# Input transfers of an attention and expert kernel regrouped on one queue, with fewer warming products

## The edit

The 384 KB transfer `front` (both weights and the first half of the input) on SyncE's queue and the 256 KB transfer `x` (the second half) on ScalarE's queue are replaced by four transfers on SyncE's queue: the first half of `x` (256 KB), the weights `w_kq` (128 KB), the second half of `x` (256 KB), and then the table as before (329 KB). The expert weights are still issued when the table has landed. The warming products ahead of the first transposes become 13, 6 by the constant and 7 of the plan. Three of the plan's landing times change.

```diff
-WARM_START = 17
+WARM_START = 6
...
-FRONT = {"w_k": DIM, "w_q": DIM, "xt": KB * DIM}
...
-ARRIVE = {("front", 0): 5.8, ("table", 0): 7.2, ("x", 1): 7.0, ("experts", 0): 11.6}
+ARRIVE = {("front", 0): 5.8, ("table", 0): 7.4, ("x", 1): 7.2, ("experts", 0): 12.0}
...
-        front_f = sb("front_f", [P, sum(FRONT.values())])
+        w_kq_f = sb("w_kq_f", [P, 2 * DIM])
...
-        x_sb = sb("x_sb", [P, KB * P])
+        x_sb = sb("x_sb", [P, HALVES, KB, P])
...
-        front_in, x_in, table_in, expert_in = (sem(n) for n in ("front_in", "x_in", "table_in", "expert_in"))
+        x_in = [sem("x_in_0"), sem("x_in_1")]
+        w_in, table_in, expert_in = (sem(n) for n in ("w_in", "table_in", "expert_in"))
...
         def need_xt(eng, half):
-            until(eng, x_in if half else front_in, 16)
+            until(eng, x_in[half], 16)
...
         @block.sync
         def _(sp):
-            sp.dma_start(front_f[:], front).then_inc(front_in, 16)
+            half_x = x.rearrange("p (h k t) -> p h k t", h=HALVES, k=KB)
+            sp.dma_start(x_sb[:, 0], half_x[:, 0]).then_inc(x_in[0], 16)
+            sp.dma_start(w_kq_f[:], w_kq).then_inc(w_in, 16)
+            sp.dma_start(x_sb[:, 1], half_x[:, 1]).then_inc(x_in[1], 16)
             sp.dma_start(table_f[:], table).then_inc(table_in, 16)
             sp.wait_ge(table_in, 16)
             sp.dma_start(expert_f[:], experts).then_inc(expert_in, 16)
...
         @block.scalar
         def _(act):
             a_ = nc.scalar
-            act.dma_start(x_sb[:], x).then_inc(x_in, 16)
             act.wait_ge(scratch_set, 1)
             a_.activation(scratch[:, 1:2], scratch[:, 0:1], ACT.Exp)
...
             def mean(e):
                 pe.wait_ge(evens_set, 1)
-                pe.wait_ge(front_in, 16)
-                mm(ps[:, bank(*e), 0:2 * DIM], evens[:], front_f[:, 0:2 * DIM], start=True, stop=True).then_inc(done[signal(e)], 1)
+                pe.wait_ge(w_in, 16)
+                mm(ps[:, bank(*e), 0:2 * DIM], evens[:], w_kq_f[:], start=True, stop=True).then_inc(done[signal(e)], 1)
```

More of the change, by code:

```diff
@@ L435, with build_program @@
 COUNT = counts()
-def build_program(nc, front, x, table, experts, out):
+def build_program(nc, w_kq, x, table, experts, out):
     ctx = ExitStack()
@@ L557, in banks @@
             return slice(PLACE[name][0], PLACE[name][1] + 1)
-        def x_turned(h):
-            tile = x_sb[:] if h else columns(front_f, FRONT, "xt")
-            return tile.rearrange("p (b d) -> p b d", d=P)
         def tokens(b):
-            return x_turned(b // KB)[:, b % KB, :]
+            return x_sb[:, b // KB, b % KB]
         def need_xt(eng, half):
-            until(eng, x_in if half else front_in, 16)
+            until(eng, x_in[half], 16)
         def tall(s):
@@ L772, in residual @@
                     need_xt(pool, h)
-                    last = g.tensor_tensor(xtb[:, KB * h:KB * h + KB], x_turned(h)[:, :, 0:Q],
+                    last = g.tensor_tensor(xtb[:, KB * h:KB * h + KB], x_sb[:, h, :, 0:Q],
                                            b_col[:, :, None].to_broadcast((P, KB, Q)), ALU.add)
@@ L939, in centred @@
                 dve.wait_ge(*of("mean", 0))
-                dve.wait_ge(front_in, 16)
-                v.tensor_tensor(w_c[:], front_f[:, 0:2 * DIM], ps[:, bank("mean", 0), 0:2 * DIM], ALU.subtract).then_inc(done[signal(e)], 1)
+                dve.wait_ge(w_in, 16)
+                v.tensor_tensor(w_c[:], w_kq_f[:], ps[:, bank("mean", 0), 0:2 * DIM], ALU.subtract).then_inc(done[signal(e)], 1)
             def statistics(e):
@@ L1487 @@
     b_q = np.repeat(np.concatenate(by_query(np.asarray(L0_attn_bq)[None])), Q, axis=0)
+    w_kq = np.ascontiguousarray(np.concatenate([by_key(t(L0_attn_Wk))] + list(by_query(t(L0_attn_Wq))), axis=1))
     tables = [b_k, b_q], [t(L0_attn_Wv), t(L0_attn_Wo), np.asarray(L0_attn_Wo), np.asarray(L0_attn_bv).reshape(DIM, 1),
@@ L1500 @@
             turned = both.transpose(2, 0, 1).reshape(DIM, -1)
-            half = KB * P
-            front = side_by_side([by_key(t(L0_attn_Wk)), np.concatenate(by_query(t(L0_attn_Wq)), axis=1), turned[:, :half]], FRONT)
-            in_maps.append({"front": front, "x": np.ascontiguousarray(turned[:, half:]),
-                            "table": side_by_side(tables[0] + masks(s) + tables[1], TABLE), "experts": experts})
+            in_maps.append({"w_kq": w_kq, "x": np.ascontiguousarray(turned), "table": side_by_side(tables[0] + masks(s) + tables[1], TABLE),
+                            "experts": experts})
     nc = bacc.Bacc("TRN2", target_bir_lowering=False, num_devices=CORES)
```

## What the kernel has to compute

```python
def reference(x, Wq, bq, Wk, bk, Wv, bv, Wo, bo, gate_w, w_gate, w_up, w_down):
    # x: (4, 1024, 128) float32
    x = x + attention(layernorm(x))     # 16 heads of 8, causal, scale 8 ** -0.5
    x = x + experts(layernorm(x))
    return x

# attention: q, k, v = h @ W.T + b; softmax(mask(q @ k.T * scale)) @ v @ Wo.T + bo
# experts:   logits = h @ gate_w.T; e = argmax(logits); rw = sigmoid(max(logits))
#            xs = rw * h; out = (xs @ w_up[e].T * silu(xs @ w_gate[e].T)) @ w_down[e].T
#            8 experts, inner width 64, one expert for each token
```

## The kernel as it stood

| | before |
|---|---|
| time, median of 3 runs | 106.5 us (106.01 to 127.27) |
| profiled execution, its own time | 105.23 us |
| span of its slowest core | 103.1 us |
| spans of the 8 cores | 102.1 to 103.1 us |
| granted clock, all cores | 1.000 |
| busy share of TensorE, VectorE, ScalarE, GpSimd | 93%, 70%, 58%, 23% |

### Its profile

How to read it: one execution, slowest core, us unless ns; L and a number is a source line. 1 busy time by engine, 2 the same in 40 slices (tenths; PEclk the granted TensorE clock), 3 DMA queues, 4 the chain that set the end, 5 groups by cost and what they waited for, 6 DMA issues and landing times.

```text
span 103.1 us, 4176 instructions; the slowest of 8 cores (102.1 to 103.1 us)
## 1 busy us (share of the span) xinstructions
PE 95.5 (93%) x1807; PEld 64.7 (63%) x1807; DVE 72.0 (70%) x155; ACT 59.4 (58%) x138; POOL 23.6 (23%) x59
## 2 busy tenths in 40 slices
PE   5989999789789999999999999999999999899990
PEld 3769997555345645543355485677688677688790
DVE  5138699999997999999988535695863510465751
ACT  5001077663239788789696997923594978224110
POOL 7506708999211001000100103002000100303000
PEclk9999999999999999999999999999999999999999
DMA  1937200079999500200040100001000100000001
GB/s 13 240 132 198 114 0 3 0 143 105 186 198 194 104 6 6 54 6 0 6 51 0 32 0 6 0 6 25 0 6 9 48 3 6 0 6 0 0 0 51
DMA packets 12098, 5.06 MB, mean 49 GB/s; under 512 B 11184, under 2 KB 11568, under 8 KB 12080
## 3 DMA queue, kind: packets, MB, share of 16 engines
q1 hardware_dynamic: 11936, 4.53, 24.3%
q10 hardware_dynamic: 144, 0.26, 0.8%
HBM read 1.78 MB, written 0.26 MB: 20 GB/s over the span
## 4 chain that ended last, share of the span: by engine, by line
PE 64%; DVE 21%; DMA 5%; POOL 4%; issue 3%; ACT 1%; POOLq 0%; DVEq 0%
PE ps L1326 17%; PE ps L1295 10%; DVE low_top L1050 9%; PE ps L1412 8%; PE ps L1266 8%; DMA front_f<-front 5%; PE ps L1424 4%; DVE top_p L1048 2%; POOL rstd L710 2%; PE ps L1159 2%; PE ps L1353 2%; PE ps L1305 2%; PE ps L1405 2%; DVE tok L1008 1%; PE ps L1390 1%
## 5 line engine op out<-in xcount | busy, mean ns | idle before, releaser
L887 ACT ACTIVATE prob<-ps 128x512 f32<-128x512 f32 (+2 forms) x80 | 39.7, 567 | 7.8 <-PE ps L1295 4.8
L1048 DVE TENSOR_REDUCE top_p<-ps 128x2 f32<-128x1024 f32 (+3 forms) x32 | 31.2, 1020 | 6.9 <-PE ps L1266 4.7
L1326 PE MATMUL ps<-prob,v_all 128*9 128x128 f32 (+3 forms) x480 | 22.8, 295 | 0.2 <-DVE sums L1039 0.2
L1266 PE MATMUL ps<-rows 48*64 48x512 bf16 (+3 forms) x192 | 16.1, 340 | 2.0 <-DVE low_top L1050 1.1
L1295 PE MATMUL ps<-rows_m,rows 50*64 50x128 bf16 (+3 forms) x480 | 16.1, 232 | 0.4
L1159 PE MATMUL ps<-still 128*128 128x256 bf16 x89 | 13.4, 305 | 1.2 <-DVE still L931 1.2
L1295 PEld LDWEIGHTS ps<-rows_m,rows 50*64 50x64 bf16 x480 | 9.4, 106 | 8.0 <-ACT prob L887 3.1
L1326 PEld LDWEIGHTS ps<-prob,v_all 128*9 128x9 f32 x480 | 9.3, 89 | 5.9 <-issue 1.4
L790 POOL CAST tok<-low_top 128x8 bf16<-128x8 f32 (+1 forms) x10 | 2.1, 212 | 43.9 <-DVE low_top L1058 39.1
L1050 DVE TENSOR_REDUCE low_top<-ps 128x2 f32<-128x256 f32 (+3 forms) x16 | 11.9, 817 | 0.0
L1159 PEld LDWEIGHTS ps<-still 128*128 128x128 bf16 x89 | 9.4, 110 | 3.7 <-DVE still L931 1.2
(11 more groups left out here) (125 smaller groups left out, 125.8 us busy)
## 6 DMA issues: line engine op xcount, KB each, us to landing
expert_f<-experts SPq DMA_DIRECT2D x1, 768.0 KB, 5.1
front_f<-front SPq DMA_DIRECT2D x1, 384.0 KB, 5.5
table_f<-table SPq DMA_DIRECT2D x1, 329.0 KB, 6.0
x_sb<-x ACTq DMA_DIRECT2D x1, 256.0 KB, 5.7
out<-y SPq DMA_DIRECT2D x1, 128.0 KB, 1.7
out<-y SPq DMA_DIRECT2D x2, 64.0 KB, 1.6
rows<-tok SPq DMA_TRANSPOSE x6, 4.7
rows_m<-tok SPq DMA_TRANSPOSE x4, 2.7
```

The source lines that it names most:

```text
L887: a_.activation(prob[:, i % NB, r, 0:2 * cols], ps[:, PLACE["load", i][r], 0:2 * cols], ACT.Exp, scale=SCALE).then_inc(done[signal(e)], 1)
L1048: v.tensor_reduce(top_p[:, n, :, j, a], scores, AX.X, ALU.max).then_inc(done[signal(e)], 1)
L1266: last = mm(ps[half:half + Q, to[r], 0:keys], query_rows(held, n)[:, j, half:half + Q], key_rows(held, u, KB * a, keys // P)[:, :, s, :], ...
L1326: last = mm(ps[32 * g:32 * g + VCOLS, BANK_V, q0:q0 + cols], v_all[:, j, u * GH + g, :], prob[:, i % NB, r, at + s * cols:at + (s + 1) * c ...
```

## Expected

In the head TensorE's queue order sets the pace, then VectorE. Scaling of the keys 0.3 to 0.8 us earlier was to save 0.6 us of 106.5 us; forecast 106.0 us, range 104.8 to 107.3 us (8 in 10).

## Measured

Run time went up by 1.9%.

The kernel after takes 108.61 us (median of 4 runs, 107.79 to 109.47), the kernel before 106.46 us; the ratio is 1.0194, with a 95% interval of 1.0123 to 1.0265. It is slower by 1.9%, and the forecast was 106.0 us.

What follows compares the result with a forecast made beforehand.

Steps and rivals of the forecast that it cites:

- Clock: Head: with 13 warming products the clock has not risen when transposes start; some doubled transposes cost nothing, as VectorE paces them.
- the strongest way to a slower kernel: TensorE at 1.2 GHz through preparation and both key projections, about 2.7 us doubled, 108.8 us; slower by over 2%: 0.07.
- the sum: Head: preparation and keys gain 0 to 0.5 us, second root earlier; scaling of keys starts 0.3 to 0.8 us earlier.
- Arrivals: Head transfers: first 256 KB land near 4.6 us, first transposes about 1.6 us earlier; table lands at 7.2 to 7.8 us.
- Gain: Scaling of the keys starts 0.3 to 0.8 us earlier; VectorE, full behind it, passes on most, 0.6 us of 106.5 us.
- GpSimd's second root: Head: VectorE sat idle 0.54 us for it at 12.52 us; GpSimd gets to it earlier after the change.

## Looking back

### Why the prediction was wrong

**The main cause.** The loss of 1.9% comes from the 11 warming products taken away, through TensorE's clock. With the warming alone shortened the kernel took 108.13 us, a ratio of 1.0197; with the transfers alone changed it took 106.54 us, 1.0027, which is no measurable difference; and with the whole change and 8 products on zeros in the two waits behind it took 106.35 us, 1.002. On four of eight cores of the profiled execution TensorE was still at 1.2 GHz when it ran out of work at 5.9 us, and it stayed there through the preparation of the weights, the first key projection and part of the second: 8 key products took 2.05 us there and 1.14 us on the others. Those cores ended at 106.0 to 106.2 us, the others at 102.6 to 103.0 us, and the time is that of the slowest. The three other executions in the ratio left no trace. Their slowest cores (105.7 to 106.8 us) had a mean granted clock of 0.968, and as the trace's entries for the clock begin with its first rise, it must have been low again at some time behind that; with the waits filled no core of the nine executions in the ratio was below 0.982. That speaks for the same waits as the cause, but where in the kernel this loss fell is not shown.

**Clock: the mechanism named, the chance missed.** The prediction described exactly this as the strongest way to a slower kernel, at 108.8 us, and 108.6 us was measured; but it gave it 0.07 and left 108.6 us outside its range (104.8 to 107.3 us). The step that failed is the tacit one that the clock would rise soon after the warming, so that only some transposes ran at half rate, which VectorE hides; the sum held nothing for the clock. Measured, the low clock cost 2.62 us on a late core of the profiled execution. That the price of 108.8 us came so near is in part luck. It stood for a clock that stays low through both key projections, at 2.7 us; by the rows of that core this would have cost about 3.5 us (0.77 for the preparation and twice 1.36 for the keys, an estimate), and the clock rose in the second. The prediction argued from the rows of one core. The trace of before had the warning on all eight, in the time that the same 24 products took:

```profile
core 5 of [0, 1, 2, 3, 4, 5, 6, 7], span 102.1 us
...
1.25 4.13 PE L1159 MATMUL ps<-still 128*128 128x256 bf16 x24 [1.25 <-DVE still L931]
```

```profile
core 4 of [0, 1, 2, 3, 4, 5, 6, 7], span 103.0 us
...
1.25 4.99 PE L1159 MATMUL ps<-still 128*128 128x256 bf16 x24 [1.25 <-DVE still L931]
```

At the slow rate 24 products take about 5.3 us (13 take 2.96 us, and each further one 256 columns at 1.2 GHz, 0.213 us); each at the fast rate saves 0.107 us. So about 11 were fast on core 5 and about 3 on core 4: the clock rose near 4.0 us on the one and near 5.7 us on the other. The trace's clock entries begin at 4.02 and 5.79 us. The moment differs by 1.8 us from core to core under the same work, and the time of eight cores is set by the unluckiest. Thirteen products end at 4.0 us, when the luckiest core has just risen. The Trainium skill, TensorE: Matmul & The Clock Gate, Part 1, says that the number of slow matmuls at a kernel's start varies from run to run, as the monitor behind the gate doesn't start with the kernel; the trace agrees, as far as the eight cores of one execution can show it, with 4.13 to 4.99 us for the same 24 products.

**Arrivals: the table right, the first half too late.** The prediction put the first half's landing near 4.6 us and the first transposes 1.6 us earlier. It had landed by 4.0 us, when the warming ended, and the transposes started 2.4 us earlier than on the slowest core of before. The 202 GB/s behind that estimate are what the core moved over both queues in one stretch; the stretches behind it, up to 6.4 us, had 198 to 339 GB/s. It put the table at 7.2 to 7.8 us; it landed at 7.1 to 7.8 us. It said that the preparation, and the keys behind it, stand behind the table in TensorE's order, so that the early first half is worth little; that held on the four early cores, where TensorE waited 0.5 to 0.9 us for the table at 7.16 to 7.32 us.

**Gain: oversized.** The prediction expected VectorE's scaling of the keys 0.3 to 0.8 us earlier, as GpSimd's second root, for which VectorE had waited 0.54 us, would be early, and 0.6 us of that at the end. On the early cores the first part held: the scaling started at 11.57 to 11.74 us, against 12.52 us on the slowest core of before, and it waited 0.28 us for the key products in place of the root. The step that failed is that VectorE passes it on. A later row of VectorE, the scaling of the queries, waits, by way of ScalarE, for TensorE's chain from the table on. First the slowest core of before, then core 0 of after:

```profile
14.72 0.42 DVE L971 TENSOR_TENSOR kq<-ps,rq 128x256 f32<-128x256 f32 x1
```

```profile
14.08 0.42 DVE L968 TENSOR_TENSOR kq<-ps,rq 128x256 f32<-128x256 f32 x1 [0.20 <-ACT rq L818]
```

From there to the end another 0.2 to 0.5 us went on three of the four early cores to a wait for the transposes of the maxima by DMA; core 3 of after has, in its waits,

```profile
PE ps L1292 <- DMA rows_m<-tok: 0.3, 1, 0.3
```

and no core of before has such a wait. The slowest of the four early cores ended at 103.0 us, the slowest core of before at 103.1 us. With the clock problem taken away by filled waits the ratio is 1.002, by the longer warming 1.0027: no gain is left. One reason is the table. Its landing moves from 5.6 to 7.2 us over the cores to 7.1 to 7.8 us, when it goes as the fourth transfer of one queue, issued at 2.18 us in place of 1.25 us. The key products behind it started at 7.53 to 8.76 us over the cores of before, at 7.87 to 8.63 us with the transfers alone changed and at 8.10 to 9.10 us with the waits filled, so the slowest core won 0.1 us or lost 0.3 us there. The Trainium skill, DMA: Bandwidth & Descriptors, "Issuing engines are not separate DMA queues", says that transfers issued from several engines run on the same 16 DMA engines, and that issuing from several saves only the sequencers' time to issue. The trace agrees as far as it goes: the table's issue came 0.93 us later. How much of its later landing is that and how much its place behind the other bytes was not measured apart.

### What to carry to other kernels

Products that only keep TensorE warm are part of the critical path's insurance: count them by the core whose clock rises last, read from the duration of equal products on every core, and not by when the first input lands. The input that arrived earlier was worth nothing here, as a later input in the engine's fixed order did not, and the engine then stood idle before its clock had risen. When the spans of the cores differ by 3 us, compare an early and a late core row by row; a mean or the slowest core alone hides that it is a matter of chance per core.

### What the runs showed of the hardware

- The granted clock in the profile was 1.00 in the very stretch in which TensorE ran at half rate. From 9 to 13 us, core 2 of after and core 3 of after were both full, with 31 and 60 products of the same kinds. Their rows, with busy time (and products) of TensorE, its weight loads, VectorE, ScalarE and GpSimd, then granted clock, DMA share and GB/s:

```profile
9.00:13.00 4.00, 4.00 (x31) 3.66 (x30) 0.42 (x4) 0.39 (x1) 2.42 (x4) 1.00 0.64 197
```

```profile
9.00:13.00 4.00, 4.00 (x60) 3.54 (x59) 2.80 (x8) 0.41 (x2) 2.18 (x4) 1.00 0.41 164
```

- The reason lies in the record and not in the chip: the trace's entries for the clock begin with the first rise (at 13.57, 14.04 and 13.65 us on cores 1, 4 and 7 of after; core 2 has none), and the figure takes all that has no entry as 1.00. So a mean of 1.00 can hide a late first rise, and a mean clearly below 1 shows a fall behind it. With the transfers alone changed, core 6 ended at 104.0 us with a mean of 0.983, and its clock reads 0.50 from 28.8 to 32.2 us.
- With 24 products on zeros from 1.25 us on, the clock rose at 4.02 to 5.79 us over the eight cores of before, and at 4.26 to 6.21 us with the transfers alone changed.
- Once missed, the rise came late. On core 2 of after TensorE was busy almost without a pause from 6.96 us and was at 2.4 GHz only in the second half's key products: 1.65 us for eight of them, about 4 slow and 4 fast, so near 13.6 us, 6.6 us later. With the shorter warming alone, core 6 started at 6.73 us and its clock rose at 12.03 us. What sets this delay, and whether transposes and float32 products weigh less than the products on zeros, was not tried.
- An idle stretch after the rise did no harm in these two traces: with the shorter warming alone, core 2 waited 0.83 us and went on at the fast rate, and core 5 of after waited 1.00 us.
